# Split query and key products in the first self-attention, weights of three stages loaded ahead, and an interleaved feed-forward in a two-layer perceiver

### What does this kernel compute?

```python
# layer 0: cross-attention (16 heads of 16) over the context
x = x + xattn0(ln(x), ctx)
# self-attention, 16 heads of 64, with a positional term and a causal mask;
# q, k, v = ln(x) @ qkv: 256 -> 3 * 1024
x = x + attn0(ln(x))
# feed-forward with rounded rows and ternary weights, 256 -> 1024 -> 256, GELU and layer norm between
x = x + ffn0(ln(x))
# layer 1: cross-attention with a key mask
x = x + xattn1(ln(x), ctx)
# gated self-attention (16 heads of 16), mixed with a 4-head attention, then with another one, then Wo
x = x + attn1(ln(x))
# a shared expert and 8 routed experts, 256 -> 128 -> 256, squared ReLU, the best expert(s) of each row
x = x + experts(ln(x))
```

### Which lines change?

Queries and keys of groups 1 to 7 of the first self-attention are made from split products: GpSimd splits the norm's output once and the query and key weights of each group as they arrive; group 0 keeps f32 products. Weights of three later stages get places of their own at the end of SBUF (the second cross-attention's mask, context and split parts, and the experts' weights; the first self-attention's weights take the place of the context ring of the `ahead` jobs), and their loads no longer wait for the part before to end. GpSimd's splits for the two cross-attentions wait for new events: the end of the norm in the first, the last row scales of the feed-forward in the second. VectorE's wait for constants at the very start moves behind the first norm. In the feed-forward, ScalarE's two copies of turned rows stand between GELU tiles, one `ahead` job moves to before the last four tiles, and the copies of the later jobs are placed around the first rounding of hidden rows.

```diff
+    def sb_top(self, name, shape, dt=F32):
+
+        self.end -= 32 * math.ceil(math.prod(shape[1:]) * (1 if dt == U8 else 4) / 32)
+        return self.nc.alloc_sbuf_tensor_at(name, shape, dt, offset=self.end)
...
-        dve.wait_ge(const_in, 48)
         for t in range(TT):
             if t % (TT // 2) == 0:
                 dve.wait_ge(x_in[2 * t // TT], 16)
             c.norms[0].follow(dve, t)
+        dve.wait_ge(const_in, 48)
...
+        self.place = c.sb("ahead_ctx", [P, self.RING, DC * NKV], F32, self.context_scope)
+        self.ctx_t = [self.place[:, j, :].rearrange("p (k n) -> p k n", k=DC) for j in range(self.RING)]
...
+    def wait_place(self, sp):
+
+        groups = 8
+        sp.wait_ge(self.c.sem("w_part_done"), groups - 1)
+        sp.wait_ge(self.c.sem("w_act_moved"), 6 * groups)
+        sp.wait_ge(self.c.sem("w_v_bias_copied"), groups)
...
+    early = c.sb_top if ahead else lambda name, shape, dt=F32: c.sb(name, shape, dt, scope)
+    mask = early(f"{layer}x_mask", [P, B, NKV], U8)
     pad_bias = c.sb(f"{layer}x_pad_bias", [P, B, NKV], BF16, scope)
-    ctx_t = [c.sb(f"{layer}ctx{i}", [P, DC, NKV], F32, scope) for i in range(2)]
+    ctx_t = [early(f"{layer}ctx{i}", [P, DC, NKV]) for i in range(2)]
...
-        if use:
-            sp.wait_ge(x_ready, TT * norm_use)
...
         weights.wait(pool)
-        if use:
-            pool.wait_ge(x_ready, TT * norm_use)
+
+        if ahead:
+            pool.wait_ge(*ahead.quiet)
+        else:
+            pool.wait_ge(c.sem("xn_ready"), TT)
...
+        if first:
+            load(0, 0)
+            load(1, 1)
+        elif groups > 2:
...
+        def split_weights(g, slot, pair):
+
+            if not isinstance(g, int):
+                pool.wait_ge(act_moved, unit_act * (g0 + g - 2) + 4)
+            pool.wait_ge(w_in[slot], 16 * loads * (pair + 1))
+            raw = w[slot][:, 0:2].rearrange("p a k n -> p (a k) n")
+            high, low = (part[:] for part in split.weights[slot])
+            pool.tensor_tensor(high, raw, bc(c.ones[:], 1, 2 * DC), ALU.mult).then_inc(split.w_high, 1)
+            pool.wait_ge(split.w_high, g)
+            pool.tensor_tensor(low, raw, high.bitcast(F32), ALU.subtract).then_inc(split.w_done, 1)
+
+        split_weights(1, 1, 0)
+        for n in range(NH):
+            for k in range(DC):
+                at = slice(n * BANK, (n + 1) * BANK)
+                raw, high, low = (a[:, k, at].rearrange("p (a n) -> p a n", n=P) for a in (xin, *split.x))
+                pool.tensor_tensor(high, raw, bc(c.ones[:], 1, BANK // P), ALU.mult).then_inc(split.x_high, 1)
+                pool.wait_ge(split.x_high, DC * n + k + 1)
+                pool.tensor_tensor(low, raw, high.bitcast(F32), ALU.subtract).then_inc(split.x_done, 1)
+        with pool.Fori(1, groups // 2) as i:
+            for slot in range(2):
+                split_weights(2 * i + slot, slot, i)
...
+                in_parts = split and not (isinstance(g, int) and g == 0)
+                if in_parts and u == 0:
+                    pe.wait_ge(split.w_done, g)
+                if isinstance(g, int) and g == 1 and in_parts and a == 0:
+                    pe.wait_ge(split.x_done, DC * (n + 1))
                 for k in range(DC):
-                    ins = pe.matmul(bank, w[slot][:, a, k, :], xin[:, k, n * BANK:(n + 1) * BANK],
-                                    start=(k == 0), stop=(k == DC - 1))
+                    if in_parts:
+                        ins = split_products(pe, bank, [part[:, DC * a + k, :] for part in split.weights[slot]],
+                                             [part[:, k, n * BANK:(n + 1) * BANK] for part in split.x],
+                                             start=(k == 0), stop=(k == DC - 1))
+                    else:
+                        ins = pe.matmul(bank, w[slot][:, a, k, :], xin[:, k, n * BANK:(n + 1) * BANK],
+                                        start=(k == 0), stop=(k == DC - 1))
                 ins.then_inc(act_done, 1)
...
+    w_tile = [place[:, 2 * i:2 * i + 2].rearrange("p j n -> p (j n)")[:, 0:size] for i in range(2)]
+    w_pos = [place[:, 2 * i:2 * i + 2].rearrange("p j n -> p (j n)")[:, size + 1:size + 1 + P] for i in range(2)]
...
+    early_loads = Stage()
+    early_loads.sync, core.first.sync = core.first_loads, core.more_loads
+    return [early_loads, prep, core.first, core, scaling, out]
...
-        sp.wait_ge(x_ready, TT * norm_use)
+
+        sp.wait_ge(x_ready, TT * (norm_use - 1))
...
+        experts.load_first(sp)
...
+    ahead.quiet = (norm.scaled, 21)
...
-    UP, BEFORE = range(0, 2), range(2, 7)
+    UP, MIDDLE, BEFORE = range(0, 2), range(2, 3), range(3, 7)
...
             turn_rows(pair)
         pe.wait_ge(ahead.moved, len(UP))
         turn_inverse(1)
+        ahead.project(pe, MIDDLE)
         for t in range(HALF, TT):
             up(t)
         ahead.project(pe, BEFORE)
...
         gelu(1)
         quantise_rows(1)
         gelu(2)
+        move_rows(PAIR)
         gelu(3)
-        for pair in range(PAIR, 2 * PAIR):
-            move_rows(pair)
+        move_rows(PAIR + 1)
         move_inverse(1)
+        ahead.move(act, MIDDLE)
         for t in range(HALF, TT):
             gelu(t)
-        ahead.move(act, BEFORE)
+        ahead.move(act, BEFORE[:2])
         for a, group in enumerate(GROUPS):
             for t in group:
                 quantise_hidden(t, a)
+            if a == 0:
+                ahead.move(act, BEFORE[2:])
             for t in group:
                 move_hidden(t)
                 ahead.move(act, DOWN[t])
...
+    def load_first(self, sp):
+        sp.dma_start(self.up_sh[0][:], self.dram["L1_ffn_Ws1"].rearrange("(k p) n -> p k n", p=P)).then_inc(self.sh_in, 16)
+        sp.dma_start(self.down_sh[0][:], self.dram["L1_ffn_Ws2"]).then_inc(self.sh_in, 16)
+        sp.dma_start(self.wr[:], self.dram["L1_ffn_Wr"].rearrange("(k p) n -> p k n", p=P)).then_inc(self.wr_in, 16)
+        for slot in range(2):
+            self.load_up(sp, slot, slot)
+            self.load_down(sp, slot, slot)
...
-        sp.wait_ge(x_ready, TT * norm_use)
-        sp.dma_start(up_sh[0][:], dram["L1_ffn_Ws1"].rearrange("(k p) n -> p k n", p=P)).then_inc(sh_in, 16)
-        sp.dma_start(down_sh[0][:], dram["L1_ffn_Ws2"]).then_inc(sh_in, 16)
-        sp.dma_start(wr[:], dram["L1_ffn_Wr"].rearrange("(k p) n -> p k n", p=P)).then_inc(wr_in, 16)
```

More of the change, by code:

```diff
@@ L18 @@
+import math
 from contextlib import ExitStack
@@ L80, in __init__ @@
         self.nc, self.ctx = nc, ctx
+        self.end = nc.sbuf_usable_end // 32 * 32
         self.sems = {}
@@ L397, in __init__ @@
         self.context_scope, self.scope = ExitStack(), ExitStack()
-        self.ctx_t = [c.sb(f"ahead_ctx{j}", [P, DC, NKV], F32, self.context_scope) for j in range(self.RING)]
+        self.place = c.sb("ahead_ctx", [P, self.RING, DC * NKV], F32, self.context_scope)
+        self.ctx_t = [self.place[:, j, :].rearrange("p (k n) -> p k n", k=DC) for j in range(self.RING)]
         self.weights = Loads(c, "L1x_weights", 6)
@@ L407, in load_weights @@
         load_cross_weights(self.c, self.dram, sp, "L1", self.weights)
+    def wait_place(self, sp):
[3 more added lines that the diff above has]
+        sp.wait_ge(self.c.sem("w_v_bias_copied"), groups)
     def load(self, sp, b):
+        if b == 0:
+            self.wait_place(sp)
         if b >= self.RING:
             sp.wait_ge(self.done, b - self.RING + 1)
-        sp.dma_start(self.ctx_t[b % self.RING][:], self.dram["ctx"][b]).then_inc(self.ctx_in[b % self.RING], 16)
+        sp.dma_start(self.ctx_t[b % self.RING], self.dram["ctx"][b]).then_inc(self.ctx_in[b % self.RING], 16)
     def project(self, pe, jobs):
@@ L661, in cross_attention @@
     wq, wk, wv, wo, bo, cols = c.cross_weights[layer]
-    mask = c.sb(f"{layer}x_mask", [P, B, NKV], U8, scope)
+    early = c.sb_top if ahead else lambda name, shape, dt=F32: c.sb(name, shape, dt, scope)
+    mask = early(f"{layer}x_mask", [P, B, NKV], U8)
     pad_bias = c.sb(f"{layer}x_pad_bias", [P, B, NKV], BF16, scope)
-    ctx_t = [c.sb(f"{layer}ctx{i}", [P, DC, NKV], F32, scope) for i in range(2)]
+    ctx_t = [early(f"{layer}ctx{i}", [P, DC, NKV]) for i in range(2)]
     k_feat = None if ahead else [c.sb(f"{layer}k{i}", [P, DC, NKV], F32, scope) for i in range(2)]
@@ L675, in cross_attention @@
     o_scaled = c.sb(f"{layer}os", [P, DC * P], F32, scope)
-    w_parts = [[c.sb(f"{layer}x_{n}{i}", [P, DC, D], F32R, scope) for n in ("high", "low")]
+    w_parts = [[early(f"{layer}x_{n}{i}", [P, DC, D], F32R) for n in ("high", "low")]
                for i in range(1 if ahead else 2)]
-    ctx_parts = [[c.sb(f"{layer}ctx_{n}{i}", [P, DC, NKV], F32R, scope) for n in ("high", "low")]
+    ctx_parts = [[early(f"{layer}ctx_{n}{i}", [P, DC, NKV], F32R) for n in ("high", "low")]
                  for i in range(2)]
@@ L1024, in wide_attention @@
```

(89 more changed lines are left out.)

### What does the profiler show before the change?

The page is one execution under the profiler, slowest core; times in us unless marked ns, Lnnn a source line. Parts: engine busy times, 40 slices in busy tenths (PEclk is TensorE's granted clock), DMA queues, the critical chain, the costliest instruction groups (busy, mean ns, idle before and its releaser), DMA issues.

```text
span 892.4 us, 19218 instructions
## 1 busy us (share of the span) xinstructions
PE 763.1 (86%) x7492; PEld 559.4 (63%) x7492; DVE 560.9 (63%) x1242; ACT 381.6 (43%) x993; POOL 259.5 (29%) x312
## 2 busy tenths in 40 slices
PE   1899999589999997998868999868989878876997
PEld 1588887456665776837736667644578654634886
DVE  6477787614544543696866888865478651439567
ACT  0367766122333231155626767712345532411453
POOL 3446675250000000030026555321355303003252
PEclk9999999879999998978989999987999998967899
DMA  5221120121000300003011111004000000001011
GB/s 185 71 61 37 39 89 2 33 74 36 22 23 22 121 1 1 4 21 94 25 60 37 40 46 37 2 5 157 1 1 0 1 1 1 1 1 54 12 41 48
DMA packets 26044, 33.66 MB, mean 38 GB/s; under 512 B 3809, under 2 KB 17265, under 8 KB 25970
## 3 DMA queue, kind: packets, MB, share of 16 engines
q1 hardware_dynamic: 25970, 32.63, 11.8%
HBM read 31.55 MB, written 1.05 MB: 37 GB/s over the span
## 4 chain that ended last, share of the span: by engine, by line
PE 62%; DVE 17%; ACT 13%; issue 4%; DMA 2%; SPq 1%; DVEq 0%; ACTq 0%
PE psum L1133 9%; ACT L1p L861 7%; PE psum L332 5%; PE psum L1162 5%; PE psum L71 4%; PE psum L425 3%; PE psum L72 3%; PE psum L73 3%; PE psum L792 3%; PE psum L1784 3%; PE psum L782 2%; PE psum L1685 2%; PE psum L805 2%; PE psum L1188 2%; PE psum L1147 2%
## 5 line engine op out<-in xcount | busy, mean ns | idle before, releaser
L861 ACT ACTIVATE L0p<-psum,L0nm 128x256 f32<-128x256 f32 x128 | 59.0, 473 | 41.2 <-DVE L0nm L895 41.2
L861 ACT ACTIVATE L1p<-psum,L1nm 128x256 f32<-128x256 f32 x128 | 59.0, 473 | 32.9 <-DVE L1nm L895 32.9
L1133 PE MATMUL psum<-xn_feat,a_w 128*128 128x512 f32 x128 | 59.9, 621 | 3.2 <-DMA a_wp<-in_L_attn_pos 2.5
L283 PE MATMUL psum<-identity,xn_tok 128*128 128x128 f32 x80 | 20.4, 429 | 41.9 <-DVE xn_tok L234 41.4
L1913 POOL TENSOR_SCALAR f_inv_back<-f_inv_top,f_winv 128x4 f32<-128x4 f32 x2 | 0.5, 270 | 187.5 <-DVE f_back L628 187.5
L1484 POOL TENSOR_TENSOR n_qd<-q_feat,head_rows 128x512 f32<-128x512 f32 x32 | 34.1, 1085 | 48.6 <-PE psum L1514 26.9
L895 DVE TENSOR_REDUCE L1nm<-psum 128x1 f32<-128x256 f32 (+1 forms) x96 | 42.8, 501 | 6.8 <-PE psum L782 6.7
L1133 PEld LDWEIGHTS psum<-xn_feat,a_w 128*128 128x128 f32 x128 | 24.5, 197 | 32.8 <-issue 30.5
L1328 DVE TENSOR_REDUCE a_nm<-psum 128x8 f32<-128x512 f32 x16 | 11.0, 685 | 53.3 <-PE psum L1196 53.3
L283 PEld LDWEIGHTS psum<-identity,xn_tok 128*128 128x128 f32 x80 | 15.1, 219 | 46.7 <-DVE xn_tok L234 27.4
L895 DVE TENSOR_REDUCE L0nm<-psum 128x1 f32<-128x256 f32 (+1 forms) x96 | 42.8, 501 | 1.4 <-PE psum L782 1.3
(11 more groups left out here) (322 smaller groups left out, 2219.2 us busy)
## 6 DMA issues: line engine op xcount, KB each, us to landing
L0ctx<-in_ctx SPq DMA_DIRECT2D x16, 256.0 KB, 2.7
ahead_ctx<-in_ctx SPq DMA_DIRECT2D x16, 256.0 KB, 2.7
L1ctx<-in_ctx SPq DMA_DIRECT2D x16, 256.0 KB, 2.6
a_w<-in_L_attn_w SPq DMA_DIRECT2D x8, 385.5 KB, 2.9
f_raw<-in_w_t SPq DMA_DIRECT2D x8, 256.0 KB, 3.5
x_tok<-in_x SPq DMA_DIRECT2D x2, 512.0 KB, 4.6
a_wo<-in_L_attn_out_kernel SPq DMA_DIRECT2D x1, 1024.0 KB, 7.1
m_up_raw<-in_L_ffn_W SPq DMA_DIRECT2D x8, 128.0 KB, 2.2
```

The costliest lines, as they stand in the source:

```text
L283: ins = pe.transpose(bank(k)[:, m, h * P:(h + 1) * P], c.xn_tok[:, 2 * k + h, m * P:(m + 1) * P], c.identity[:])
L861: ins = act.activation(probs[slot][:, i, :], c.psum[:, i, 0:NKV], ACT.Exp, bias=neg_max[:, slot, i:i + 1], accum_out=row_sum[:, slot, i:i ...
L1133: ins = pe.matmul(bank, w[slot][:, a, k, :], xin[:, k, n * BANK:(n + 1) * BANK], start=(k == 0), stop=(k == DC - 1))
```

### How long did it take before?

| | before |
|---|---|
| time, median of 3 runs | 888.65 us |
| the profiled execution: its time, its span | 894.35 us, 892.4 us |
| granted TensorE clock, mean of the span | 0.936 |
| TensorE busy (matmul) | 763.1 us, 86% |
| VectorE busy | 560.9 us, 63% |
| ScalarE busy | 381.6 us, 43% |
| GpSimd busy | 259.5 us, 29% |
| chain of waits: TensorE, VectorE, ScalarE, issue, DMA | 62%, 17%, 13%, 4%, 2% |

### Did it help?

Faster: a run takes 3.3% less time than it did.

The changed kernel takes 859.91 us, the median of its runs, beside 889.83 us for the kernel before in the same set: a ratio of 0.9673, 95% interval 0.9612 to 0.9733. In a later set the same two kernels took 858.93 and 895.67 us, a ratio of 0.9631 (0.9547 to 0.9714). So the gain is 30 us in one set and 37 us in the other, and what differs is mostly the kernel before, whose runs spread from 880 to 900 us over the sets while TensorE's granted clock in them went from 0.953 down to 0.931. One of the four runs of the changed kernel in the first set took 2464.92 us, at a granted clock of 1.00; why is not known, and the ratio leaves it out. The profiled execution after has a span of 856.9 us (its own time 858.78 us), before it was 892.4 us.

What follows compares the result with a forecast made beforehand. TensorE was taken to bound the first self-attention, and norms on VectorE and late weights the seams between parts. Savings on norms, weights, products and feed-forward summed to 37 us, giving 852 us, range 843 to 864 us.

Steps and rivals of the forecast that it cites:

- Norms: Quiet norms: 6 and 1 us at the start, 3 us before cross-attention 2, 4.5 us before the experts.
- quiet Newton steps at the start: First norm: tiny VectorE steps take 0.17 us instead of 1.19 us without GpSimd splitting beside them, returning 6 us.
- constants that are not awaited: Kernel start: VectorE no longer waits for the constants before the first norm, about 1 us.
- Late weights: Loads no longer awaited: 2.5 us before the first self-attention, 3 us before the second.
- Products: First self-attention, groups 1 to 7: three split products at 690 ns replace one f32 at 883 ns, saving 10.8 us.
- Feed-forward: Hidden rows rounded after two key jobs instead of five: about 6 us, up to 9 us if TensorE keeps its clock.
- The sum: Whole kernel: all terms together save 37 us, ending at 852 us.
- The way to end slower: Split products at 427 ns cost 22 us in the loop, late splits cancel other gains: 911 us; slower chance 0.02.

### Why the forecast of 852 us held, and which of its steps did not

The main cause of the gain is that TensorE waits less at the seams between parts, and the largest share of that is VectorE's norms running clear of GpSimd's splits: with the splits alone moved back to their old moments, three norms took 11.1 us longer. Next come the split products of the first self-attention, 10.5 us when they alone were put back to f32, and the filled gap of the feed-forward, whose stretch fell from 69.4 to 62.1 us. Earlier loads and constants seem to make up most of the rest; only the constants, 1.75 us, were put back alone. These figures are of stretches: the time of the whole kernel rose by 9.0 us with the f32 products and by only 3.2 us with the old moments of the splits, as the granted clock moved other stretches.

- **Norms: right as a sum.** The forecast had 6 us from quiet Newton steps at the start, 1 us from constants that are not awaited, 3 us before the second cross-attention and 4.5 us before the experts, 14.5 us together. The three stretches became 7.0, 2.8 and 4.6 us shorter, 14.3 us. With the constants' wait alone put back, the first split product came 1.75 us later, so that term was under-sized by 0.75 us and the quiet steps at the start, worth about 5 us, were over-sized by 1 us. The mechanism is that of the Trainium skill, "SBUF — State Buffer", section "SBUF: two separate sides": some VectorE operations and GpSimd's share one pair of ports, and whichever starts first holds it for its whole instruction. The traces agree: a step of 0.17 us that starts with a split took 1.28 us, the length of the split, and a copy out of PSUM beside a split took its usual 0.69 us.
- **Part of that is given back.** Behind the first norm of the changed kernel GpSimd's split of 1.3 us took 3.35 us beside VectorE's mask operation of 2.81 us, and TensorE's first split product waited for the last split until 24.13 us, 0.8 us after ScalarE's last copy of queries (23.30 us). The forecast had not looked at this second collision.
- **Late weights: right as a sum, by the traces alone.** The forecast had 2.5 us before the first self-attention and 3 us before the second. The stretches became 3.0 and 2.2 us shorter in one profile of the changed kernel, 1.5 and 3.9 us in another; the granted clock in them was 0.81 and 0.68 in the first, 0.69 and 0.81 in the other. The waits for loads are gone in both, but no run put the loads alone back.
- **Products: mechanism right, size right by luck.** The forecast had 883 ns for an f32 product and 690 ns for three split ones, 10.8 us over 56. The quickest group took 708 ns, but over all seven groups it was 756 ns, as TensorE starts each unit slowly and waits in two groups for ScalarE's copy of queries, up to 1.1 us: 42.3 us instead of 50.1 us, a saving of 7.8 us. The whole loop still became 10.6 us shorter, because stands of TensorE that the forecast had not looked at, and for which the profile shows no release, fell from 3.7 to 0.8 us; with the products alone put back to f32 they were there again, 3.6 us. Why they go with the f32 products is not shown. TensorE sets that loop, as forecast: with f32 products it took 146.7 us although all loads came early.
- **Feed-forward: right sum, wrong reason.** The forecast gave about 6 us to ScalarE's earlier rounding of hidden rows, and up to 9 us if TensorE kept its clock across its gap. The stretch fell by 7.3 us. But with the rounding alone put back behind all four jobs the stretch took 61.2 us, no longer than with the whole change, and with the gap put back (the job and ScalarE's two copies together) it rose to 65.9 us. TensorE had stood 2 us before the last four tiles, which then ran at 0.50 to 0.53 of the clock for 10.5 to 10.9 us instead of 5.9 us. With that repaired, VectorE's chain of statistics and scales bounds the stage, and when ScalarE rounds is hidden. By these profiles early rounding is worth something only with the gap there: 65.9 us against 69.4 us before.
- **Left out: the clock elsewhere.** Group 0's f32 products, which the change does not touch, took 7.3 us instead of 9.6 us, at a granted clock of 0.99 instead of 0.73. The narrow attention of the second self-attention took 110.6 us instead of 106.3 us, at 0.92 instead of 0.97: TensorE stood 1.71 us there before and after the change, but only after it did the clock fall behind. That loss of 4.3 us stood in both profiles of the changed kernel, and as much or more (110.6 to 114.0 us) in all others with split products, but not in the one profile with the f32 products put back (106.3 us). What ties it to the change stays open; no run isolated it.
- **The sum.** 36.8 us were forecast. The profiled spans differ by 35.5 us, the medians by 29.9 us in one set and 36.7 us in the other. By the stretches of the first profile the norms gave 14.3 us, the late weights 5.2 us, the loop 10.6 us, the feed-forward 7.3 us and group 0 another 2.3 us, and the narrow attention took 4.3 us back. So the sum was met in part by luck: the shorter stands in the loop, 2.9 us that it did not have, made up for what the products lacked, and the feed-forward's 1.3 us above its 6 us for most of what the clock took. The forecast's terms were read from an execution of 894.35 us and taken off a median of 888.65 us, and that difference of 5.7 us is near to what the first set fell short.
- **The way to end slower did not come.** It had the split products at 427 ns. The granted clock was 1.00 in the loop, and they mostly started 226 to 233 ns apart.

### What carries over to other kernels?

Look at tiny VectorE operations in a trace: where one takes as long as a GpSimd instruction beside it, try moving the GpSimd work by a few microseconds before shortening either; here the move was worth 11.1 us in three norms. Ahead of a stretch of products, look for a TensorE gap that work which has to be done anyway can fill, and price it with the clock behind it: here a gap of 2.1 us was followed by four tiles that took 5 us longer. Then ask which engine bounds the stage next before counting a second repair. And where runs of one kernel spread by 2% with the clock, judge an edit by its own stretch in the trace, and take the whole-kernel time as a check only.

### What was not expected of the hardware?

- The collision works both ways: a GpSimd split of 1.3 us took 3.35 us beside a VectorE operation from SBUF to SBUF, while one beside a copy from PSUM took 1.28 us.
- Three fp32r products of 128x128 by 128x512 (708 ns in the quickest group, 756 ns on average) took less than one f32 product (883 ns), which stands in the trace as two matmul records.
- Between the kernel before and the changed one, stretches of code that the change does not touch became 2.3 us shorter or 4.3 us longer along with the granted clock; the same 1.71 us stand of TensorE was followed by products at their usual 1.9 us in one kernel and of 3.5 us in another.
